# New run-length tables for the order of slices of head, attention and delta rule, and local layers

**Profiler page.** How to read it: one execution, slowest core, us unless ns; L and a number is a source line. 1 busy time by engine, 2 the same in 40 slices (tenths; PEclk the granted TensorE clock), 3 DMA queues, 4 the chain that set the end, 5 groups by cost and what they waited for, 6 DMA issues and landing times.

```text
span 2359.8 us, 53988 instructions
## 1 busy us (share of the span) xinstructions
PE 1791.8 (76%) x22372; PEld 1103.3 (47%) x22372; DVE 1371.6 (58%) x2969; ACT 1297.2 (55%) x3418; POOL 538.3 (23%) x597
## 2 busy tenths in 40 slices
PE   4687466986788677886788777977878686976877
PEld 3343234454445544454445544455445444455435
DVE  7644457464756557475756657464846557464554
ACT  1565347661675438662775548662775448661534
POOL 1322031220503032120503031220503031210330
PEclk9899677996889777997889877996889787996999
DMA  8424520012100200002100220012200220010000
GB/s 246 125 68 112 124 71 18 2 22 56 30 3 17 55 20 18 2 18 60 30 3 17 55 20 18 2 21 61 25 3 17 56 20 18 2 21 16 17 0 21
DMA packets 130209, 88.90 MB, mean 38 GB/s; under 512 B 75426, under 2 KB 120908, under 8 KB 126892
## 3 DMA queue, kind: packets, MB, share of 16 engines
q1 hardware_dynamic: 124332, 64.47, 11.5%
q10 hardware_dynamic: 2560, 14.68, 2.7%
q0 software_dynamic: 3072, 6.30, 2.1%
HBM read 41.77 MB, written 28.97 MB: 30 GB/s over the span
## 4 chain that ended last, share of the span: by engine, by line
PE 42%; ACT 20%; DVE 15%; issue 14%; POOL 6%; DMA 2%; SPq 1%; DVEq 0%; ACTq 0%; POOLq 0%
ACT work_a L809 6%; PE PS L1318 5%; PE PS L599 4%; ACT area_b L1512 3%; PE PS L1427 3%; POOL area_b L1698 3%; PE PS L1396 2%; ACT work_a L829 2%; PE PS L571 2%; PE PS L1345 2%; PE PS L609 2%; PE PS L507 2%; PE PS L1438 2%; DVE work_a L947 2%; PE PS L755 2%
## 5 line engine op out<-in xcount | busy, mean ns | idle before, releaser
L809 ACT ACTIVATE work_a<-PS,work_a 128x512 bf16<-128x512 f32 (+3 forms) x512 | 267.4, 554 | 81.0 <-DVE work_a L947 80.3
L1698 POOL TENSOR_TENSOR area_b<-area_b,tables 128x256 f32<-128x256 f32 x256 | 207.9, 832 | 383.3 <-DVE area_b L1606 383.1
L947 DVE TENSOR_REDUCE work_a<-PS 128x2 f32<-128x1024 f32 (+3 forms) x256 | 200.3, 818 | 72.5 <-PE PS L484 71.8
L829 ACT ACTIVATE work_a<-PS 128x1024 f32<-128x1024 f32 (+1 forms) x192 | 169.6, 883 | 125.9 <-PE PS L484 125.5
L1512 ACT ACTIVATE area_b<-PS,neg_max 128x128 f32<-128x128 f32 x512 | 183.8, 391 | 38.1 <-DVE neg_max L1619 38.0
L1318 PE MATMUL PS<-wqkv,area_b 128*128 128x512 f32 x384 | 193.0, 634 | 8.3 <-DVE area_b L1606 7.7
L599 PE MATMUL PS<-work_a 128*64 128x512 f32 (+3 forms) x1024 | 180.9, 453 | 0.0
L1712 POOL TENSOR_TENSOR rstd_b<-var_eps_b,minus_half 128x4 f32<-128x4 f32 x16 | 16.4, 1027 | 663.6 <-DVE var_eps_b L119 663.6
L1345 PE MATMUL PS<-area_b 64*64 64x128 f32 (+1 forms) x2048 | 150.9, 294 | 20.5 <-ACT area_b L1512 14.7
L1345 PEld LDWEIGHTS PS<-area_b 64*64 64x64 f32 x2048 | 121.2, 148 | 54.1 <-issue 25.7
L537 PE MATMUL PS<-work_a 64*128 64x512 bf16 (+3 forms) x512 | 80.9, 361 | 81.2 <-ACT work_a L809 71.4
(11 more groups left out here) (310 smaller groups left out, 4093.2 us busy)
## 6 DMA issues: line engine op xcount, KB each, us to landing
work_a<-stack_d SPq DMA_DIRECT2D x32, 512.0 KB, 8.0
stack_d<-area_b SPq DMA_DIRECT2D x48, 192.0 KB, 3.1
v_back<-area_b ACTq DMA_DIRECT2D x16, 512.0 KB, 5.8
v_back<-area_b ACTq DMA_DIRECT2D x16, 384.0 KB, 3.7
stack_d<-area_b SPq DMA_DIRECT2D x32, 128.0 KB, 2.7
area_b<-in_L_attn_x_dram SPq DMA_DIRECT2D x4, 512.0 KB, 6.5
stack_d<-work_a SPq DMA_DIRECT2D x4, 512.0 KB, 7.2
work_a<-xnT_d SPq DMA_DIRECT2D x8, 256.0 KB, 3.0
```

The costliest lines, as they stand in the source:

```text
L809: nc.scalar.activation(dump0[:, n % 2 * T:n % 2 * T + (i + 1) * P], PS[:, a:a + (i + 1) * P], ACT.Exp, bias=neg_max0[:, k:k + 1], accum_ou ...
L829: nc.scalar.activation(probsT[:, a:a + 2 * n].rearrange("p (e c) -> p e c", e=2), PS[:, 0:1024].rearrange("p (e c) -> p e c", e=2)[:, :, 0 ...
L947: nc.vector.reduce_max(neg_max0[:, 2 * g * NT + i:(2 * g + 2) * NT:NT], at[:, :, Q_AT[i]:Q_AT[i] + (i + 1) * P], AX_X, negate=True).then_i ...
L1698: nc.gpsimd.tensor_tensor(to[:, n, :, r, :], src[:, n, :, 1 - r, :], table(2 * n + 1, t)[:, 32 * r:32 * r + 32].unsqueeze(1).to_broadcast( ...
```

**Old kernel.**

| what | value |
|---|---|
| median of three runs | 2362.27 us (2359.35 to 2368.01) |
| profiled execution: span | 2359.8 us (no other time of its own is given) |
| TensorE matmul busy | 1791.8 us, 76% |
| TensorE weight load busy | 1103.3 us, 47% |
| VectorE busy | 1371.6 us, 58% |
| ScalarE busy | 1297.2 us, 55% |
| GpSimd busy | 538.3 us, 23% |
| chain that ended last | PE 42%, ACT 20%, DVE 15%, issue 14%, POOL 6% |

**Task.**

```python
def _L0_attn_ref(x, Wq, Wk, Wv, Wo):             # 16 heads, causal
    scores = jnp.einsum('bhqd,bhkd->bhqk', q, k) / scale
    attn = jax.nn.softmax(jnp.where(causal, -jnp.inf, scores), axis=-1)
    return einsum('bhqk,bhkd->bhqd', attn, v) @ Wo   # heads joined
def _L0_ffn_ref(x, w_gate, c_fc, c_proj):        # 8 experts, top 2, capacity 512
    ...
def _L1_attn_ref(hs, ...):                       # delta rule, chunks of 32, 4 heads
    # causal convolution and silu of q, k, v; L2 norms; gates
    # a triangular inverse in each chunk, then over the chunks, one after the other:
    def step(S, inp):
        u_new = u_i - w_i @ S
        o_i = q_i @ S + a @ u_new
        S = S + jnp.einsum('bhck,bhcv->bhkv', k_i, u_new)
        return (S, o_i)
    # mixed with a running mean over the tokens, normalised, @ Wo
def _L1_ffn_ref(x, ...):                         # local layers, 2 of them
    def _layer(x, ...):
        q, k, v = jnp.split(shift_token(x) @ wqkv, 3, axis=-1)
        q, k = rotary_xpos(l2norm(q) * qs, l2norm(k) * ksc)
        x = x + local_attention(q, k, v) @ wo    # windows of 64, softmax
        h = layer_norm(shift_token(x)) @ w1 + b1
        a, g = jnp.split(h, 2, axis=-1)
        return x + (a * gelu(g)) @ w2 + b2
    ...
```

**Change tried.** The strings of the five engines in `ORDER` are replaced, that of SyncE among them. A run such as B7 is seven slices of stream B. The number of slices of each stream on each engine stays the same (45 of H, 744 of A, 624 of B), and no slice has another content. The new tables are made of one head, six equal periods and an end; the old ones differ from period to period. The cut shows the tensor table at the head and around the end of the second period, and one line each of the scalar and vector tables.

```diff
         ORDER = {
             "tensor":
-                "H13 A6 H1 A13 H1 A1 H2 A1 H1 A1 H2 A1 H1 A1 H2 A1 H1 A1 H5 A2 H1 A1 H2 A9 H1 A1 H4 A1 H1 A3 H1 A8 H1 A1 "
...
-                "B1 A4 B1 A5 B1 A1 B1 A2 B2 A1 B1 A2 B1 A1 B2 A4 B2 A1 B1 A1 B1 A1 B1 A1 B1 A3 B5 A2 B3 A2 B2 A1 B1 A2 B5 "
-                "A1 B2 A7 B7 A1 B1 A1 B1 A1 B3 A19 B2 A1 B1 A1 B1 A2 B1 A2 B1 A1 B1 A1 B1 A1 B2 A2 B4 A2 B2 A1 B2 A1 B3 "
...
+                "H12 A3 H1 A4 H1 A12 H1 A1 H2 A1 H2 A1 H1 A1 H1 A2 H7 A1 H1 A2 H1 A1 H2 A9 H2 A1 H3 A1 H1 A6 H1 A4 H1 A2 "
...
+                "A3 B2 A1 B1 A1 B1 A2 B1 A1 B2 A2 B1 A1 B2 A1 B1 A1 B5 A1 B1 A1 B2 A1 B1 A1 B1 A2 B2 A2 B4 A4 B1 A2 B2 A1 "
+                "B1 A1 B1 A9 B1 A1 B2 A2 B1 A1 B1 A2 B1 A1 B2 A3 B1 A2 B2 A2 B1 A1 B1 A2 B1 A1 B4 A1 B1 A1 B2 A2 B2 A2 B1 "
+                "A1 B3 A1 B5 A1 B1 A1 B2 A1 B3 A2 B1 A2 B1 A1 B2 A1 B1 A1 B1 A19 B2 A3 B2 A1 B1 A1 B1 A2 B1 A1 B2 A2 B1 "
...
             "scalar":
...
-                "A1 B1 A2 B9 A1 B4 A1 B1 A1 B1 A1 B3 A12 B1 A7 B1 A1 B1 A1 B1 A2 B1 A1 B1 A2 B3 A2 B1 A2 B3 A1 B2 A2 B4 "
...
+                "B1 A2 B5 A4 B3 A1 B2 A1 B4 A1 B1 A1 B1 A1 B2 A1 B7 A2 B1 A3 B3 A7 B1 A13 B1 A2 B3 A2 B1 A2 B3 A3 B1 A2 "
...
             "vector":
...
-                "A1 B2 A3 B1 A3 B3 A3 B3 A2 B2 A4 B4 A2 B3 A1 B2 A1 B1 A1 B2 A1 B5 A1 B2 A1 B2 A1 B1 A4 B3 A2 B2 A1 B2 "
...
+                "B1 A2 B1 A3 B1 A1 B1 A4 B1 A2 B1 A2 B1 A2 B1 A2 B2 A1 B1 A2 B1 A1 B1 A1 B1 A1 B1 A4 B2 A1 B1 A1 B1 A1 B2 "
...
```

**Estimate beforehand.** The prediction took TensorE as nearest to a bound but not full (matmuls busy 234.05 of 300 us). A quarter of 115.6 us of waits, some 29 us, off 2362 gave about 2333, stated as 2335 us; range 2270 to 2400 us.

**Outcome.** Run time went down by 1.6%.

The changed kernel takes 2325.43 us (median of four runs, 2313.33 to 2335.69) against 2362.98 us before: ratio 0.984, 95% interval 0.9812 to 0.9869, 37.6 us less. The profiled execution took 2335.69 us, the longest of the four, with a span of 2333.9 us; its gain over the span before, 25.9 us, is thus smaller than the median's.

The account below looks back on a forecast made before the run.

Parts of the forecast that it names:

- Every engine still runs the same instructions, so no busy time goes away.: All engines: the change acts on the order alone, so only waiting can move; no size of its own.
- The wait at the product of the inverse (L684): TensorE in the delta rule: 32.6 us of waiting, part of 115.6 us of which a quarter might be filled.
- one block of seven local slices: Tensor table ahead of L684: the old period has this block after A7; the new one spreads eight local slices.
- The waits for exponentials (L537) and rotated rows (L1297): TensorE waited 47.1 us at L537 and 35.9 us at L1297, part of 115.6 us in 1650 us.
- The quarter, 29 us: TensorE's waits at L537, L1297 and L684, 115.6 us together: if a quarter is filled, some 29 us go.
- The state chain unchanged: End of the delta rule: still no local slice inside it on TensorE; given nothing, waits of L755 on L1086 stay.
- A uniform period that doesn't fit each batch, as the way to slower: One more wait in each of seven periods, 5 us each taken, ends at 2397 us; chance of slower 0.28.
- The upper end, 2397 us: Whole kernel, if each of the seven periods gets one more wait of 5 us; the stated range ends at 2400.
- the lower, 2270 us: Whole kernel: fast end of the predicted range, 2270 us; chance of faster 0.56.

**Why the time was forecast well and its reason was not.**

The main cause of the gain is ScalarE's order in the front of the delta rule. With only this front in the new order, in the six equal periods, the kernel took 2327.7 us against 2363.4, 35.7 us less. The front is the start of the delta rule, from the transposes over the three silus to the first pair product; a period is the work from one batch's local layers to the next. When ScalarE's table alone was left old in the front, the kernel took 2376.1 us: nothing was won. In the old order ScalarE took local softmax exponentials between the second and the third silu; that cost two more table loads of 1.283 us in each period and delayed the sigmoids behind them. With the 12 table loads put back into the new order of the front the kernel took 2349.4 us: 21.6 of the 35.7 us are the loads. TensorE's wait for the sigmoids (L644, 500 to 2150 us) follows: 0.9 us with the new front, 13.8 with its loads put back, 22.0 with ScalarE left old. In the old kernel it was only 3.9 us; there 58 more matmuls of the local layers stood ahead of the pair products in five of six periods, which the new order runs behind the first of them. So ScalarE's order was shown to be needed; whether it is enough without the other engines' order was not measured.

- **"Every engine still runs the same instructions, so no busy time goes away."** This failed. A table load stands wherever ScalarE goes on to a function of another table (written in the kernel at L774, automatic at L865), so an order decides their number: 14 loads, 18.0 us of ScalarE, are gone. The Trainium skill, page "ScalarE: Activation LUTs", advises in its section "Rules for kernel authors" to do all functions of one table set before switching; the kernel with the 12 loads put back agrees, 21.6 us slower. TensorE's busy time moved too: in the six periods the same matmuls took 1223.9 us instead of 1241.7, with 426.0 us at half clock instead of 475.5. Only the rest of the gain there, 21.6 of 39.4 us, was waiting, as the forecast had it.
- **The wait at the product of the inverse (L684) as one of three waits to be filled.** This failed. The wait did go, from 32.6 to 3.8 us, but the time didn't: with only the back of the delta rule in the new order the kernel took 2370.8 us against 2363.4, 7.4 us longer, and 26.3 us of waiting stood at the local layer norm's transposition (L1410) instead. TensorE now came to that transposition too early, and most of the wait stood there. The forecast's "one block of seven local slices" ahead of L684 holds, besides, for one of the six old periods alone; in the other five the seven are split in two.
- **The waits for exponentials (L537) and rotated rows (L1297).** They were counted in the 115.6 us of which a quarter should be filled. L537 grew from 47.1 to 58.0 us, L1297 fell by only 2.7. The quarter, 29 us, was a guess with no row behind it, and that it came near the measured 37.6 was luck: the three waits together fell by 20.6 us, from 115.6 to 95.0, while the wait at L1410, which it did not name, grew by 26.0.
- **Attention.** The forecast named no reason here but waits. With only the attention in the new order the kernel took 2336.9 us, 26.5 us less, and in the stretch that gained, from the second pass to the delta rule's first transposes, the same matmuls took 77.1 us a period instead of 80.2, with 7.1 us at half clock instead of 14.3; waits fell by half as much, from 10.8 to 9.2 us. The low clock was noted for the state chain, where nothing could be gained, and not looked for where TensorE was nearly full.
- **The state chain unchanged.** Right: 15.1 and 14.5 us a period from its first product to the next period, and the waits at its products (L755) for L1086 the same 25.0 us over the whole trace.
- **A uniform period that doesn't fit each batch, as the way to slower.** It hardly applied to the six equal periods, which are worth 53.5 us together. The loss comes with the rest: with the head, the last period and the end left old the kernel took 2309.9 us, 15.5 us less than with them. In the traces the last period grew from 263.6 to 272.6 us; the head's start of the local layers moved by 3.7 us, which is no more than kernels with the same head differ among themselves (322.3 to 329.9 us). But of the 25.1 us between the profiled spans of these two kernels 12.2 stand in the six periods, whose order is the same in both, so the new head and end were not shown to lose all of it themselves.
- **The range and the chances.** The upper end, 2397 us, has its working; the lower, 2270 us, has none. The gain is 1.6%; if 2% divides faster from same, the outcome had the smallest chance, 0.16, although the forecast's own 2335 us (1.2% less) lies there as well.

The sum is thus: front -35.7, attention -26.5, back of the delta rule +7.4, which is -54.8 us against -53.5 measured for the six periods in one; with head, last period and end +15.5, itself the difference of two measured kernels, -39.3 us against -37.6. What stays open is which slice lifts the clock in the attention, and what makes up the front's gain beyond the loads: with the loads put back the kernel was still 14.9 us faster than before, and in its trace TensorE's idle time had fallen by 14.2 us and its busy time had stayed. The two copies and four exponentials that left the gap between the silus, and the 58 matmuls that moved, are candidates that no run separated.

**What to carry to other kernels.**

When two streams are woven on ScalarE, count the table loads of the order before anything else: an activation of another table between two functions of one table costs two loads, and on a serial chain they come in full (15.4 us of loads put back, 21.6 us longer). A wait that is covered by slices of another stream is a gain only if these slices aren't missed at the next wait; look for the place where the waiting turns up. Where TensorE is nearly full, compare its busy time for the same matmuls, not its waits alone, and see first that the two stretches hold the same matmuls.

**What was not expected of the hardware.**

A switch of tables costs hardly more than the load in these rows: the copy ahead of the load at L865 ends at 1566.61 us, the load starts at 1566.62 and takes 1.28, and the silu starts at 1567.92. The Trainium skill, page "ScalarE: Activation LUTs", section "What ACT_TABLE_LOAD costs", states 1283 ns for the load, which all loads here show, and about 1380 ns of drain beside it, which this timeline does not show: over the 120 loads of the trace before, the median gap is 18 ns ahead of the load and 12 ns behind it. For this kernel the measured 1.3 us a switch decides.

Equal tables don't give equal periods. Six periods of the changed kernel with the same order took 255.1 to 264.7 us; the shortest had 57 us at half clock, the longest 84 us.
